# Two PSUM evictions moved from VectorE to ScalarE, two loads put later, and the steps of a two-layer transformer kernel ordered anew

**Profiler page.** The page is one execution under the profiler, slowest core; times in us unless marked ns, Lnnn a source line. Parts: engine busy times, 40 slices in busy tenths (PEclk is TensorE's granted clock), DMA queues, the critical chain, the costliest instruction groups (busy, mean ns, idle before and its releaser), DMA issues.

```text
span 186.6 us, 6982 instructions; the slowest of 8 cores (184.6 to 186.6 us)
## 1 busy us (share of the span) xinstructions
PE 169.2 (91%) x2976; PEld 102.6 (55%) x2984; DVE 123.9 (66%) x268; ACT 117.5 (63%) x150; POOL 67.2 (36%) x153
## 2 busy tenths in 40 slices
PE   7879988897999997999999999999996988999993
PEld 2434443443445463476888688889962533344463
DVE  3689999998999689945313412013466999997254
ACT  4985637664868966999895349960001948467950
POOL 5762324767496385322426130200011226112000
PEclk9999999999999999999999999999999999999999
DMA  4759359652403204960001001200000450000001
GB/s 72 235 162 235 56 111 202 182 139 74 119 5 122 69 4 79 220 222 0 4 0 47 0 7 40 77 4 4 4 4 4 112 141 12 4 7 12 9 4 32
DMA packets 12656, 13.22 MB, mean 71 GB/s; under 512 B 3656, under 2 KB 9600, under 8 KB 12560
## 3 DMA queue, kind: packets, MB, share of 16 engines
q1 hardware_dynamic: 11200, 11.71, 24.4%
q10 hardware_dynamic: 1424, 1.05, 2.3%
HBM read 6.93 MB, written 0.16 MB: 38 GB/s over the span
## 4 chain that ended last, share of the span: by engine, by line
PE 56%; DVE 19%; DMA 11%; issue 4%; POOL 4%; ACT 2%; SPq 1%; POOLq 0%; DVEq 0%; ACTq 0%
PE psum L1045 23%; DVE neg_max L673 13%; DMA q_stack<-maxT 10%; PE psum L1188 8%; PE psum L1167 5%; PE psum L1137 5%; PE psum L1050 4%; PE psum L1052 4%; PE psum L1051 4%; DMA x_in<-x 1%; SPq L461 1%; PE psum L1059 1%; ACT probs L975 1%; DVE maxT L684 1%; POOL above L1313 1%
## 5 line engine op out<-in xcount | busy, mean ns | idle before, releaser
L975 ACT ACTIVATE probs<-psum 128x1024 f32<-128x1024 f32 (+1 forms) x64 | 56.6, 917 | 27.6 <-PE psum L1167 27.3
L673 DVE TENSOR_REDUCE neg_max<-psum 128x2 f32<-128x1024 f32 (+2 forms) x64 | 67.0, 1086 | 6.8 <-PE psum L1141 6.5
L870 DVE SCALAR_TENSOR_TENSOR acc<-psum,gate,acc 128x128 f32<-128x128 f32 x32 | 9.8, 346 | 34.1 <-PE psum L1045 34.1
L1188 PE MATMUL psum<-probs,v_ones 128*32 128x256 f32 (+3 forms) x384 | 31.9, 422 | 0.0
L1403 POOL TENSOR_SCALAR_AFFINE_SELECT probs<-probs 128x512 f32<-128x512 f32 x32 | 20.4, 640 | 31.4 <-ACT probs L975 31.4
L1045 PE MATMUL psum<-expert_w_out,probs 128*32 128x128 f32 x1024 | 29.9, 273 | 0.1
L1045 PEld LDWEIGHTS psum<-expert_w_out,probs 128*32 128x32 f32 x1024 | 27.8, 110 | 1.5 <-issue 1.3
L1167 PE MATMUL psum<-q_stack,k_stack 64*128 64x256 bf16 (+3 forms) x192 | 21.6, 291 | 4.6 <-DMA q_stack<-maxT 4.1
L1015 ACT ACTIVATE probs<-psum,col 128x512 f32<-128x512 f32 (+1 forms) x40 | 23.2, 646 | 1.5 <-PE psum L1052 1.3
L1137 PE MATMUL psum<-k_stack,q_stack 64*128 64x512 bf16 (+3 forms) x136 | 19.5, 315 | 2.5 <-ACT probs L975 1.2
L1167 PEld LDWEIGHTS psum<-q_stack,k_stack 64*128 64x128 bf16 x192 | 7.0, 94 | 19.0 <-DMA q_stack<-maxT 7.3
(11 more groups left out here) (157 smaller groups left out, 225.4 us busy)
## 6 DMA issues: line engine op xcount, KB each, us to landing
raw_in<-w_expert_in SPq DMA_DIRECT2D x8, 256.0 KB, 5.5
expert_w_out<-w_expert_out SPq DMA_DIRECT2D x8, 256.0 KB, 4.1
k_stack<-part SPq DMA_DIRECT2D x14, 128.0 KB, 3.7
q_stack<-part SPq DMA_DIRECT2D x10, 128.0 KB, 2.7
projs<-proj SPq DMA_DIRECT2D x1, 512.0 KB
q_stack<-k_stack SPq DMA_DIRECT2D x4, 128.0 KB, 4.9
k_stack<-part ACTq DMA_DIRECT2D x4, 128.0 KB, 3.5
win<-w_in SPq DMA_DIRECT2D x2, 256.0 KB, 6.3
```

Source lines behind the costliest of these rows:

```text
L673: eng.tensor_reduce(neg_max[:, q % 2, :, xs[0]:xs[-1] + 1, i], src, AX_X, ALU.max, negate=True).then_inc(vector_done.sem, 1)
L975: eng.activation(dst, src, ACT.Exp, scale=SCALE).then_inc(probs_ready.sem, 1)
L1188: ins = eng.matmul(sum_bank[COLUMN * c:COLUMN * c + V_COLS, q0:q1], v_ones[u][:, j, g // 2 * QH + c, col0:col0 + V_COLS], probs[:, order.s ...
```

**Timings so far.**

| what | value |
|---|---|
| time, median of 3 runs | 190.74 us (190.34 to 191.0) |
| the profiled execution's own time | 188.49 us |
| its span on the slowest core (2) | 186.6 us |
| spans of the 8 cores | 184.6 to 186.6 us |
| busy: TensorE, VectorE, ScalarE, GpSimd | 169.2, 123.9, 117.5, 67.2 us |
| matmuls on TensorE | 2976 |

**Reference program.**

```python
x = L0_attn_x                                  # (4, 512, 128)
xn = layernorm(x)
x = x + causal_attention(xn, w_qkv, w_out) + b_out \
      + block(xn)        # block: its own LN with gain, biased causal attention, Wo, residual,
                         # LN, router (top 2 of 8), 8 experts 128 -> 512 -> 128 with gelu
xn = layernorm(x)
x = x + full_attention(xn, W_query, W_key, W_val, W_out) \
      + moe(xn)          # top 2 of 8, each token's gelu(xd @ w_in[e]) by its expert, then w_out[e]
# all attentions: 16 heads of 8 channels
```

**Change tried.** ScalarE copies the turned x (`("turn", 0, "x")`) and the values of layer 0's attention (`("project", 0, 0, 2)`) out of PSUM; VectorE did both. Those who wait for the two steps wait for ScalarE's semaphore. The load of `own_half` goes behind the other loads, and the first wait counts two loads and no longer three. The string of steps with its banks, and the matmuls on zeros, are replaced; in the new string the first loads of expert weights and the last of them come later in the list.

```diff
 WARM = {
-    ('turn', 0, 'h', 1): 2, ('max', 0, 1, 0, 0, 0): 4, ('max', 0, 1, 0, 2, 1): 2,
-    ('max_turn', 0, 1, 0): 5, ('max', 0, 1, 1, 2, 0): 2, ('scores', 0, 1, 0, 0, 0): 1,
-    ('max', 0, 1, 2, 0, 0): 1, ('max_turn', 0, 1, 1): 2, ('max', 0, 1, 2, 2, 0): 1,
-    ('scores', 0, 1, 1, 0, 0): 2, ('scores', 0, 1, 2, 0, 0): 1, ('max_turn', 0, 1, 3): 1,
-    ('turn', 0, 'y', 0): 5, ('project', 0, 2, 1): 2, ('expert_in', 0, 1, 0, 0): 1, ('project', 0, 2, 2): 2,
-    ('max', 0, 2, 1, 0, 1): 3, ('scores', 0, 2, 0, 0, 0): 1, ('values', 0, 2, 0, 0): 2,
-    ('values', 0, 2, 0, 1): 1, ('scores', 0, 2, 1, 1, 0): 1, ('values', 0, 2, 1, 1): 1,
-    ('expert_out', 0, 1, 0, 3): 3, ('expert_out', 0, 1, 1, 2): 1
+    ('project', 0, 1, 0): 3, ('project', 0, 1, 1): 2, ('max', 0, 1, 0, 2, 0): 1, ('max', 0, 1, 0, 3, 0): 2,
+    ('max_turn', 0, 1, 0): 3, ('scores', 0, 1, 0, 0, 0): 4, ('max', 0, 1, 1, 2, 1): 1,
+    ('max', 0, 1, 1, 3, 0): 1, ('scores', 0, 1, 1, 0, 0): 1, ('max_turn', 0, 1, 3): 2, ('turn', 0, 'y', 0): 4,
+    ('project', 0, 2, 1): 3, ('project', 0, 2, 2): 3, ('max', 0, 2, 0, 1, 1): 1, ('max', 0, 2, 1, 1, 0): 3,
+    ('max', 0, 2, 1, 1, 1): 1, ('max', 0, 2, 2, 0, 0): 1, ('scores', 0, 2, 0, 2, 0): 2,
+    ('max', 0, 2, 3, 1, 1): 1, ('heads_spread', 0, 2, 1): 1
 }
+MOVED_BY_SCALAR = (("turn", 0, "x"), ("project", 0, 0, 2))
...
 SCORE = """
-APAAPAP5A4A0CCA1AM2BACM0CM5AAM3M0A2LM3KKD6KA1T2BM0M2M0S5M3LM5S0M3A2LKS5AM3AS0M5T4M2M5S0KKALD4M2S0S5M0VM2WLM4S0VM2S0M
-4T6VS2M0VS4M2VLM5M0NS3S5M2T4M5S0LM2VS5M0VS3M5VM0S3M5VM0M2NS4WVLS0M5VT4S2M0S5H4VS0M2S4H6S2S0LM4VLS2M5S0VVVZLT4S2M0S5H
-4VS0M2S5H4M0WS5P2PH4S2S5T0LPVVFS0LLS2LM5VVFS0LLS2P4VS0F5VLVM2S5S0F4FFVFFE5FLFE3E0FVM3LS5O2WVM0M5E2E0E5E2E0O6F2T5O1O6
-HWWWS4S1VO0O5S1HR0VS4S2S0O6VVO6VE0E2WE5HE0E2E5HE0HE3O2HO4O1O6H5O2O3O6PO4KFPFP6F0F2F6KI0D2G3M0FM4GFFGM2KGM5GGI0GI3GGY
-GI5T2M0M4M2S0M5J4S2M0VM3VS0T6J5M3M0S5VJ2S3M5S0VM2VT4S0M5VS3M0J5S2S0VVT6S3J2S0VVS5S2G4VVS5H1VG4S0VJ6VVH1H5J2H5J4GH1
+CAACPAPAKP6BA1A5A2M5AKM3AAM5M1AM4M0CA3D2A6KT4CLM0M3M5S0M3M0S5M3A2S0M3M5NAS0KVAT4M2S0KM5D4AM2S0S5M0M2VM5LNS0LM2KVS0M4
+LT6S2M0LVS5M2WVLM5M0S2S5WM2T4M5S0M2VS4M0VVS3M5LM0M5S3VM0LM3S5BVS0M5VT4S2M0VS5H4S0M2S4H6S2S0M4VS2LLM5S0VVVT6LS2M0S5H4
+VS0M2S5WH4M0S5P3T4PH0PLS2LS5VFVS0S3ZP2LVVS0FLS2M5VHF4LS0VVM2S5S0F4FVFFFFFE2E5FE0VM3S5WO2VM0M4E2E0E5E3E0F5T3WO2O5S2R4
+HO6S2S4S0VO6O2VS3S0WVO6VWHVHE0WE3E5E1E3HLLLLE5HE0E3O6KO4O3KO0O6O4H0O2O6PO2FPFP4F2F3I0F6FD4G3GM0GFM5FM3YGM5I0GGI3KGI5
+GGGT2M0M5M2S0M5J4M0VS5M2T4S0J6M2S4M0VVM4S2VS0M2VT4S0M5VS2M0J4J6S2S0VVT5J6S3S0H5VG2VS5G2S3VVS5S0VJ4J3VVVH6H5GJ3H0H5
 """
...
-        N_FIRST_LOADS, N_LOADS = 3, 6
+        N_FIRST_LOADS, N_LOADS = 2, 7
...
+                elif step in MOVED_BY_SCALAR:
+                    continue
                 elif kind == "turn":
...
-                if kind == "project" and step in order.act:
+                elif step == ("turn", 0, "x"):
+
+                    eng.wait_ge(work_full.sem, order.work[step] + 1)
+                    eng.activation(normed_T["x"][:, :], one_bank(step), ACT.Copy).then_inc(scalar_done.sem, 1)
+                    assert scalar_done.count() == order.act[step]
+                elif step == ("project", 0, 0, 2):
+
+                    eng.wait_ge(work_full.sem, order.work[step] + 1)
+                    eng.wait_ge(scalar_done.sem, order.act["clear_v", 0, 0])
+                    v = one_bank(step).rearrange("p (t n o c) -> p t n o c", t=TILES, n=HEAD_PAIRS, o=2)
+                    for odd in range(2):
+                        ins = eng.activation(v_ones[0][:, :, :, V_COLS * odd:V_COLS * odd + VALUE_ROWS:2], v[:, :, :, odd], ACT.Copy)
+                    ins.then_inc(scalar_done.sem, 1)
+                    assert scalar_done.count() == order.act[step]
+                elif kind == "project" and step in order.act:
...
-                    for dst, src in ((col[:, :], cols), (proj_qk[:, first, :, :], proj_in[:, first, :, :]),
-                                     (own_half[:, :], own.to_broadcast([P, 2]))):
+                    for dst, src in ((col[:, :], cols), (proj_qk[:, first, :, :], proj_in[:, first, :, :])):
                         eng.dma_start(dst, src).then_inc(first_loaded, 16)
                     for dst, src in ((rows[:, :], row.to_broadcast([P, N_ROW])), (projs[:, :, :], proj),
                                      *((proj_qk[:, u, :, :], proj_in[:, u, :, :]) for u in (0, 2)),
-                                     (router[:, :, :], routers), (ebias[:, :, :], expert_bias)):
+                                     (router[:, :, :], routers), (ebias[:, :, :], expert_bias),
+                                     (own_half[:, :], own.to_broadcast([P, 2]))):
                         eng.dma_start(dst, src).then_inc(loaded, 16)
```

More of the change, by code:

```diff
@@ L288, in __init__ @@
                 self.act["plain_keys"] = n_act
-            if kind in ("second", "gate_exp", "clear_v", "weight_split") or \
+            if kind in ("second", "gate_exp", "clear_v", "weight_split") or step in MOVED_BY_SCALAR or \
                     kind == "project" and step[3] < 2 and step[1:3] in CAST_BY_SCALAR and step != FIRST_QUERIES or \
@@ L1029, in bank_free @@
                         eng.wait_ge(scalar_done.sem, order.act["plain_keys"])
+                    elif user in MOVED_BY_SCALAR:
+                        eng.wait_ge(scalar_done.sem, order.act[user])
                     else:
@@ L1103, in _ @@
                         eng.wait_ge(loaded, 16 * N_LOADS)
-                    eng.wait_ge(vector_done.sem, order.dve[(("turn", b, "x"), ("turn", b, "h", 1), ("turn", b, "y", 1))[u]])
+                    if u == 0:
+                        eng.wait_ge(scalar_done.sem, order.act["turn", b, "x"])
+                    else:
+                        eng.wait_ge(vector_done.sem, order.dve["turn", b, ("h", "y")[u - 1], 1])
                     dst = bank(step)
@@ L1178, in _ @@
                     if j == 0:
-                        eng.wait_ge(vector_done.sem, order.dve["project", b, u, 2])
+                        if u == 0:
+                            eng.wait_ge(scalar_done.sem, order.act["project", b, 0, 2])
+                        else:
+                            eng.wait_ge(vector_done.sem, order.dve["project", b, u, 2])
                     last_pair = ("scores", b, u, g, j, len(score_pairs(u, j)) - 1)
```

**Effect.** Slower: a run takes 2.1% more time than it did.

The changed kernel took 194.53 us (median of 6 runs, 193.13 to 195.68) beside 190.76 us for the kernel before (190.14 to 191.80). The ratio is 1.0207, with a 95% interval of 1.0156 to 1.0258. The profiled execution took 193.13 us, with core spans of 190.1 to 191.4 us (before: 184.6 to 186.6). In all runs here the ratio leaves out executions in which one die's clock was disturbed; a median may hold them.

The account below looks back on a forecast made before the run. The prediction took VectorE to bound the kernel from about 13 to 60 us. It summed 190.74 - 1.0 (VectorE's copies) - 0.2 (the end) = 189.5 us, with a range of 187.4 to 191.7.

Parts of the forecast that it names:

- the same matmuls in either order: From 80 to 140 us: TensorE is close to full, 20.00 of 20.00 at first, so the new order counts nothing.
- 0.2 us of gain for the end: After the last value sums: one expert product moved ahead and dummy matmuls cut from 47 to 40 gain 0.2 us together.
- The gain of 1.0 us from VectorE's removed copies: About 13 to 60 us: three VectorE instructions removed, 1.5 us together, of which two thirds arrive, 1.0 us.
- The later load of `own_half`: At the start: gains nothing, as the chain runs through GpSimd's masks until 12.35 us and isn't shortened.
- The strongest counter-case: Copies wait behind ScalarE's exponentials; TensorE waits tenths of a microsecond in most quads; about 192.0 us; slower by over 0.3%: 0.19.

**Why the prediction was wrong.**

The forecast was 189.5 us, 1.2 us faster; the kernel took 194.53 us, 2.1% slower, outside the range of 187.4 to 191.7.

**The main cause is the new order of the steps from 76 us on, and in it first the stretch of the experts.** That stretch, from the last copy of the turned `a` to the last statistics of `acc`, rose from 62.2 to 65.3 us (means of the eight cores). With the order, the loads and the dummy matmuls of before put back from 76 us on, the changed kernel took 191.14 us instead of 194.53 (a ratio to before of 1.0123 instead of 1.0207). The new order sets expert products closer together, one of them behind the last expert inputs, so that 608 short matmuls follow each other where it was 544. It also issues 1 MB of weights of the second layer at 115.6 us instead of 73.5 us, right ahead of that row. In that row TensorE then stood still, on core 0 five times between 124 and 141 us, for 0.25 to 0.52 us each, where the kernel before ran 544 matmuls in 15.15 us without a gap. As means of the cores the row took 18.99 us, and 16.9 us would be its time at the rate of before. With only three of these products and the four loads moved in the kernel before, the row took 19.09 us, the stretch 65.1 us and the kernel 192.91 us, a ratio of 1.0217 (1.0113 to 1.0321). The four loads alone added 0.4 us to the row and left the time at 190.06 us; the three products alone added about 0.6 us to the row and 1.8 us to the stretch, and their time stayed unclear. So the row's loss of 2.1 us is that of the two together. That TensorE waits there for its own instructions is read from the trace: the gaps have no releaser, return every 127 matmuls, which are 254 instructions, and go with instruction transfers of 16 KB. Of the rest of the 3.1 us, 0.5 us is a wait for VectorE that the new order brought on every core.

The cores of the other die lost in another way in the profiled execution: on cores 4, 6 and 7 the row had no gap, but all four cores had a granted clock of 0.81 from about 120 to 127 us, and cores 6 and 7 again from 135 to 140 us. The loss doesn't need it. The run with the third attention of before has the same products and loads and a full clock in the whole stretch on every core; its row took 19.4 us and its stretch 65.7 us.

**The step that failed** is the sentence that from 80 to 140 us "the same matmuls in either order" stand on a full TensorE and count nothing. It took busy time for the limit, and put the new order at nothing. The matmuls are nearly the same (22 fewer lie in the stretch), and from 80 to 100 us TensorE read 20.00 busy us of 20.00 before and after; but the same 1024 short products took 32.9 us instead of 29.7, busy and idle together, once they stood closer and a large load met them, and the forecast has no term for that.

**The second loss, 2.2 us, lies in the third attention**, which went from 45.2 to 47.4 us. The forecast had 0.2 us of gain for the end. The last steps, from the last head sums to the last addition, did take 3.9 instead of 4.0 us, but what stands ahead of them had no term. With the order of before put back from the statistics of `y` on, banks and dummy matmuls included, this stretch took 45.4 us, so the new list there is its cause. How it costs this is only read from the trace. The transfer of the second quad's maxima took 3.2 to 3.9 us to land on seven of the eight cores (1.9 us on core 2) instead of 1.9 to 2.4 us. It took 3.1 to 3.7 us on all eight in the changed kernel with early loads, which has the same third attention, and 1.9 to 2.5 us where the order of before was put back. The chain of the slowest core has it, before (core 2) and after (core 1):

```profile
162.98 2.21 DMA q_stack<-maxT
...
163.93 3.17 DMA q_stack<-maxT
```

The clock also fell to half on several cores. On core 7 after the change, in 4 us windows:

```profile
160.00:164.00 4.00, 3.35 (x52) 1.44 (x48) 4.00 (x9) 2.25 (x3) 0.83 (x4) 1.00 0.00 0
164.00:168.00 4.00, 2.55 (x34) 0.74 (x26) 3.07 (x3) 1.81 (x3) 0.83 (x4) 1.00 0.06 14
168.00:172.00 4.00, 3.92 (x33) 1.08 (x33) 2.65 (x3) 1.97 (x3) 0.00 (x0) 0.57 0.04 8
```

TensorE was busy 2.55 of 4 us while it waited for that transfer, and the next window has a granted clock of 0.57, that is mostly 1.2 instead of 2.4 GHz. Such falls were on 5 of 8 cores in the third attention after the change and on one before. The three cores without one lost 1.4 to 1.5 us in this stretch, so the falls are only a part of it. The Trainium skill, "TensorE: Matmul & The Clock Gate", section "HAM oscillation — how this bites in real kernels", describes a clock that falls behind waits for data; the row agrees in kind.

**The gain of 1.0 us from VectorE's removed copies did not come.** With both copies on ScalarE but the order of before, the kernel took 190.32 us, a ratio of 1.0041 (1.0003 to 1.0080). The copy of x then started at 20.43 us instead of 18.95 us on core 0, behind two clears of the value tile on ScalarE, and the first part took 1.1 us longer. In the changed kernel the new order removes most of that delay (19.70 us on core 0). There VectorE came 0.7 us earlier to the sixth copy of the turned maxima (61.2 against 61.9 us, means), and 2.3 us earlier to the seventh (67.1 against 69.4), a step that the order also moved ahead. But the last copy of the turned `a` came at 75.7 us against 75.8, so nothing was left at the start of the experts. Where it went stays open.

**What held.** The later load of `own_half` gained nothing visible: the first maximum still started 0.05 us behind the last of GpSimd's masks on seven of the eight cores, at 12.2 us in the mean of all (before: 12.1 us). The strongest counter-case, which had the copies wait on ScalarE and TensorE wait in most of the twelve quads until about 192.0 us, had the sign right by another way: in the changed kernel the copy of x was hardly later (19.6 against 19.3 us, means), and the larger losses came from behind the first part.

**What stays open.** Putting back the loads alone (194.24 us) and the third attention alone (194.29 us) did not lower the time, though each shortened its stretch; both together gave 191.23 us. The first part, whose steps are the same in these kernels, varied by over 1 us between executions, and the slowest of eight cores sets the time. The new first part, followed by the order of before, took 191.14 us, with five cores at half clock where the two orders meet. Over the profiled executions the new first part took 75.7 to 76.9 us (five kernels, mean 76.4) and the old one 75.5 to 76.1 us (four kernels, mean 75.8). That points to a cost of its own of about half a microsecond, but with one execution each it isn't settled.

**What to carry to other kernels.**

A TensorE that reads as fully busy can still lose time: where many short matmuls follow each other, compare the time of the whole row with its count, and look in the chain for gaps without a releaser that return every 127 matmuls or so. In such a case try the large loads at another place than the microseconds just ahead of the row. When a change lays the order of many steps anew, price the order stretch by stretch on all cores, not only the instructions that were removed. Moving a copy to a less busy engine can gain nothing if that engine's program has a long instruction ahead of it.

**What the runs showed of the hardware.**

- A row of 128x32 weight loads with 128x128 fp32 matmuls ran at 27.8 ns each (15.15 us for 544). Instructions came as 16 KB transfers, one for each 127 matmuls or so. In the changed kernel TensorE stood still once for each of them on core 0, with a period of about 4.1 us for 127 matmuls that take 3.7 us; in the kernel before it did not. The Trainium skill, "Runtime: NRT & Kernel Launch", section "Instruction fetch mechanics", gives TensorE a store of 2048 instructions; 608 matmuls with their weight loads are 1216, and the gaps came nevertheless after 95 of these matmuls.
- A transfer of the maxima landed late where a 16 KB instruction transfer came soon behind its issue: 3.55 us with the instructions 1.2 us behind it (core 0, issued at 165.25 us), 3.86 us at 1.8 us (core 3), and 2.32 us where they had come 0.95 us before (core 3, the fourth quad). In the changed kernel, and in it with early loads, this holds for the second quad of every core: 3.1 to 3.9 us with the instructions 1.1 to 1.8 us behind the issue, and 1.9 us on the one core where they came 0.3 us ahead. The two come together in these rows, but no run isolates the one from the other.
- A granted clock of 0.81 appeared on all four cores of one die at about 120 us while TensorE was busy throughout, and went again at about 127 us; on two of them it came back from 135 to 140 us. The Trainium skill, "TensorE: Matmul & The Clock Gate", section "Seeing it yourself", describes a limit of 13/16 for a whole die under dense matmuls; the 0.81 agrees with it. The Trainium skill has it stay there while the load lasts; here it left after 6.7 to 6.9 us while the row of matmuls went on for another 12 us or more.
